# Flamingo block on one Trainium2 core: expert weights mixed by products of 64 rows in pairs, with the shared weights of half the banks added by TensorE instead of GpSimd

## What was changed

- The (expert, i) partitions are ordered so that i of 0 to 7 lies on partitions 0 to 63 and i of 8 to 15 on 64 to 127. One mixing product then takes 64 rows by 128 columns, and two such products, one on each half of the rows, follow each other into two banks. A bank-load is now four values of r for one half of i.
- Bank-loads are dealt out in pairs: two to VectorE, two to ScalarE. VectorE evicts with the addition as before. For those of ScalarE, TensorE first puts the shared weights into the bank with a product of 64 rows by 512 columns (`rows4`, a selection of rows of the identity), and the mixing products accumulate on it.
- GpSimd has no additions in the stage.
- The loads of the experts' weights go in halves of 64 partitions (four transfers for two), and the load of W1 in four transfers for one. Four reductions that build `rows4` are added at the start of VectorE's program.

```diff
-            load(w1n[:, :, :], W1.rearrange("(c p) h -> p c h", p=P), ld_l0)
+            for c in range(FC):
+                load(w1n[:, c, :], W1.rearrange("(v c r) h -> c v r h", c=FC, r=R2)[c], ld_l0)
...
-            sp.dma_start(tw1, TW1.rearrange("e (i r) h -> (e i) r h", r=R1)).then_inc(ld_tw.sem, 16)
-            sp.dma_start(tw2, TW2.rearrange("e (i r) f -> (e i) r f", r=R2)).then_inc(ld_tw.sem, 16)
+            for u, half in enumerate((TOP, LOW)):
+                sp.dma_start(tw1[half], TW1.rearrange("e (u i r) h -> u e i (r h)", u=2, r=R1)[u]).then_inc(ld_tw.sem, 16)
+                sp.dma_start(tw2[half], TW2.rearrange("e (u i r) f -> u e i (r f)", u=2, r=R2)[u]).then_inc(ld_tw.sem, 16)
...
             meet(pool)
-            for n in range(1, MIX, 2):
-                pool.wait_ge(m["m_ev_act"].sem, (n + 1) // 2)
-                nc.gpsimd.tensor_tensor(mixed(n), mixed(n), shared(n), ALU.add).then_inc(added.sem, 1)
...
             meet(act)
-            for n in range(1, MIX, 2):
+            for n in range(MIX):
+                if n // 2 % 2 == 0:
+                    continue
                 act.wait_ge(m["m_mm"].sem, n + 1)
                 nc.scalar.copy(mixed(n), mix_bank(n)).then_inc(m["m_ev_act"].sem, 1)
...
-            nc.vector.reduce_sum(diag16[:, :], ident[:, :].rearrange("p (e i) -> p i e", e=E), AX.X)
+            nc.vector.reduce_sum(diag8[:, :], ident[:, :].rearrange("p (e i) -> p i e", e=2 * E), AX.X)
+            chosen_rows = ident[:, :].rearrange("p (u i r) -> p r i u", u=2, r=R2)
+            for k in range(4):
+                nc.vector.reduce_sum(rows4[:, k, :, :],
+                                     chosen_rows[:, 4 + k, :, :].unsqueeze(1).to_broadcast([P, B, FI // 2, 2]), AX.X)
...
             for n in range(0, MIX, 2):
-                dve.wait_ge(m["m_mm"].sem, n + 1)
-                nc.vector.tensor_tensor(mixed(n), mix_bank(n), shared(n), ALU.add).then_inc(m["m_ev"].sem, 1)
+                own = n // 2 - n // 2 % 2 + n // 2
+                dve.wait_ge(m["m_mm"].sem, own + 1)
+                nc.vector.tensor_tensor(mixed(own), mix_bank(own), shared(own), ALU.add).then_inc(m["m_ev"].sem, 1)
...
-            for k, w in enumerate(steps):
-                n, half = divmod(k, 2)
-                if half == 0 and n >= 8:
-                    evicted = m["m_ev_act" if n % 2 else "m_ev"]
-                    pe.wait_ge(evicted.sem, (n - 8) // 2 + 1)
-                ins = mm(bank[n % 8][:, half * 256:(half + 1) * 256], w, moving, start=True, stop=True)
-                if half:
-                    ins.then_inc(m["m_mm"].sem, 1)
+            for j in range(MIX // 2):
+                by_act = j % 2 == 1
+                if by_act:
+                    for u, half in enumerate((TOP, LOW)):
+                        n = 2 * j + u
+                        if n >= 8:
+                            pe.wait_ge(m["m_ev_act"].sem, evictions(n - 8))
+                        w = w1n[half, j // 2, :] if j < R1 // 4 else w2n[half, (j // 2 - FC) * P:(j // 2 - FC + 1) * P]
+                        mm(bank[n % 8][:, :], w, rows4[half].rearrange("p k b i -> p (k b i)"), start=True, stop=False)
+                for q in range(4):
+                    for u, half in enumerate((TOP, LOW)):
+                        n = 2 * j + u
+                        if q == 0 and n >= 8 and not by_act:
+                            pe.wait_ge(m["m_ev"].sem, evictions(n - 8))
+                        to = bank[n % 8][:, q * P:(q + 1) * P]
+                        ins = mm(to, steps[4 * j + q][half], moving[half], start=not by_act, stop=not by_act or q == 3)
+                        if q == 3:
+                            ins.then_inc(m["m_mm"].sem, 1)
...
             for s in range(NS - 1):
-                pe.wait_ge(m["m_ev_act" if s % 2 else "m_ev"].sem, 13 + s // 2)
+                pe.wait_ge(m["m_ev_act" if s >= 2 else "m_ev"].sem, 13 + s % 2)
                 up(s, s)
...
             pe.wait_ge(m["m_ev"].sem, 16)
-            pe.wait_ge(added.sem, 16)
```

More of the change, by code:

```diff
@@ L107, in flamingo_two_layers @@
         tb2 = sb("tb2", [E + 1, D])
-        spread = sb("spread", [E, E, FI])
-        diag16 = sb("diag16", [P, FI])
+        spread = sb("spread", [E, 2, E, FI // 2])
+        diag8 = sb("diag8", [P, FI // 2])
         hsum = sb("hsum", [P, B])
@@ L164, in flamingo_two_layers @@
         wqv, bqv, gw1 = take(4, D), take(D), take(D)
-        gdiag = take(B, FI)
+        gdiag = take(B, FI // 2)
         wq_parts, wk_parts, wv_parts = (w[:, :].bitcast(F16).rearrange("p (i t e) -> p i t e", i=2, t=2)
@@ L198, in flamingo_two_layers @@
             w.bank = bank[2 * i:2 * i + 2]
+        rows4 = late_region[:, 512:1024].rearrange("p (k b i) -> p k b i", k=4, b=B)
         take = carve(early_region)
@@ L324, in mixed, with evictions @@
             if n < R1 // 2:
-                return mw1[:, 2 * n:2 * n + 2, :, :]
-            c, k = divmod(n - R1 // 2, R2 // 2)
-            return mw2[:, c, 2 * k:2 * k + 2, :, :]
-        def shared(n):
[L331 to L336, removed]
+                part = mw1[:, 4 * (n // 2):4 * (n // 2) + 4, :, :]
+            else:
+                c, k = divmod(n // 2 - R1 // 4, R2 // 4)
+                part = mw2[:, c, 4 * k:4 * k + 4, :, :]
+            return part[:, :, :, FI // 2 * (n % 2):FI // 2 * (n % 2 + 1)]
+        def shared(n):
+            c, k = divmod(n // 2, 2)
+            w = w1T if n < R1 // 2 else w2T[:, c - FC, :]
+            chunk = FI * R2 * c if n < R1 // 2 else 0
+            w = w[:, chunk:chunk + FI * R2].rearrange("p (i r) -> p r i", r=R2)
+            return w[:, 4 * k:4 * k + 4, FI // 2 * (n % 2):FI // 2 * (n % 2 + 1)].unsqueeze(2).to_broadcast([P, 4, B, FI // 2])
         def mix_bank(n):
-            return bank[n % 8][:, :].rearrange("p (k b i) -> p k b i", k=2, b=B)
+            return bank[n % 8][:, :].rearrange("p (k b i) -> p k b i", k=4, b=B)
+        def evictions(n):
+            return 2 * (n // 4) + n % 2 + 1
         def by_batch(t4):
@@ L389, in _ @@
             load(tb2[E:E + 1, :], b2.rearrange("(o f) -> o f", o=1), ld_l0)
-            sp.wait_ge(ld_l0.sem, 16 * 10)
-            sp.dma_start(tw1, TW1.rearrange("e (i r) h -> (e i) r h", r=R1)).then_inc(ld_tw.sem, 16)
-            sp.dma_start(tw2, TW2.rearrange("e (i r) f -> (e i) r f", r=R2)).then_inc(ld_tw.sem, 16)
+            sp.wait_ge(ld_l0.sem, 16 * 13)
+            for u, half in enumerate((TOP, LOW)):
+                sp.dma_start(tw1[half], TW1.rearrange("e (u i r) h -> u e i (r h)", u=2, r=R1)[u]).then_inc(ld_tw.sem, 16)
+                sp.dma_start(tw2[half], TW2.rearrange("e (u i r) f -> u e i (r f)", u=2, r=R2)[u]).then_inc(ld_tw.sem, 16)
             sp.dma_start(wq1[:, :], Wq.rearrange("d h e -> d (h e)")).then_inc(ld_l1a.sem, 16)
@@ L491, in _ @@
                 nc.gpsimd.tensor_tensor(scaled, source, power, ALU.mult).then_inc(added.sem, 1)
-                pool.wait_ge(added.sem, MIX // 2 + n + 1)
+                pool.wait_ge(added.sem, n + 1)
                 nc.gpsimd.tensor_tensor(lo, scaled, hi, ALU.subtract).then_inc(split_lo.sem, 1)
@@ L865, in _ @@
             dve.wait_ge(consts.sem, 3)
-            nc.vector.tensor_copy(spread[:, :, :], ident[0:E, 0:E].unsqueeze(2).to_broadcast([E, E, FI]))
-            nc.vector.reduce_sum(diag16[:, :], ident[:, :].rearrange("p (e i) -> p i e", e=E), AX.X)
+            nc.vector.tensor_copy(spread[:, :, :, :], ident[0:E, 0:E].unsqueeze(1).unsqueeze(3).to_broadcast([E, 2, E, FI // 2]))
+            nc.vector.reduce_sum(diag8[:, :], ident[:, :].rearrange("p (e i) -> p i e", e=2 * E), AX.X)
[3 more added lines that the diff above has]
+                                     chosen_rows[:, 4 + k, :, :].unsqueeze(1).to_broadcast([P, B, FI // 2, 2]), AX.X)
             nc.vector.reduce_sum(quads[:, :], ident[:, :].rearrange("p (j n) -> p n j", j=4), AX.X)
@@ L990, in _ @@
             dve.wait_ge(m["m_rep"].sem, 1)
-            nc.vector.tensor_tensor(gdiag, grep[:, :].unsqueeze(2).to_broadcast([P, B, FI]),
-                                    diag16[:, :].unsqueeze(1).to_broadcast([P, B, FI]), ALU.mult).then_inc(m["m_rep"].sem, 1)
+            nc.vector.tensor_tensor(gdiag, grep[:, :].unsqueeze(2).to_broadcast([P, B, FI // 2]),
+                                    diag8[:, :].unsqueeze(1).to_broadcast([P, B, FI // 2]), ALU.mult).then_inc(m["m_rep"].sem, 1)
             dve.wait_ge(m["m_b1_ps"].sem, 1)
@@ L1022, in _ @@
                         dve.wait_ge(m["m_ev"].sem, 8)
-                        dve.wait_ge(added.sem, 8)
+                        dve.wait_ge(m["m_ev_act"].sem, 8)
                     stage_weights((n - 22) // 2, (n - 22) // 2)
@@ L1490, in turn_gate_weights @@
             def turn_gate_weights():
-                pe.wait_ge(ld_l0.sem, 16 * 10)
+                pe.wait_ge(ld_l0.sem, 16 * 13)
                 pe.wait_ge(a["a_x1T"].sem, 1)
@@ L1522, in _ @@
             pe.wait_ge(m["m_g"].sem, 1)
```

(15 more changed lines are left out.)

## The computation

```python
h = relu(einsum('bsh,oh->bso', x, gate_w1) + gate_b1)
g = (einsum('bso,eo->bse', h, gate_w2) + gate_b2).mean(axis=1)      # 16 x 8
mW1 = W1 + einsum('be,efh->bfh', g, TW1)                            # 16 x 512 x 128
mb1 = b1 + g @ Tb1
mW2 = W2 + einsum('be,ehf->bhf', g, TW2)                            # 16 x 128 x 512
mb2 = b2 + g @ Tb2
u = gelu(einsum('bsh,bfh->bsf', x, mW1) + mb1[:, None, :])
out = einsum('bsf,bhf->bsh', u, mW2) + mb2[:, None, :]
```

## The kernel as it stood

| | us |
|---|---|
| median of 3 runs | 703.5 (702.5 to 704.51) |
| the profiled execution, its own time | 704.32 |
| its span | 702.6 |
| PE busy | 642.9 (92%) |
| DVE busy | 598.7 (85%) |
| ACT busy | 541.9 (77%) |
| POOL busy | 209.9 (30%) |

### Profiler output for the unedited kernel

The page is one execution under the profiler, slowest core; times in us unless marked ns, Lnnn a source line. Parts: engine busy times, 40 slices in busy tenths (PEclk is TensorE's granted clock), DMA queues, the critical chain, the costliest instruction groups (busy, mean ns, idle before and its releaser), DMA issues.

```text
span 702.6 us, 17822 instructions
## 1 busy us (share of the span) xinstructions
PE 642.9 (92%) x6175; PEld 500.0 (71%) x6175; DVE 598.7 (85%) x1809; ACT 541.9 (77%) x1914; POOL 209.9 (30%) x230
## 2 busy tenths in 40 slices
PE   2986999996888999999999999999999999999977
PEld 2883887865565777777767777787767777787746
DVE  3993798977589999999999999999999999989683
ACT  4837255554758989898898889898898889898845
POOL 3531677500211413132221403132221403131211
PEclk9998999998889999999999999999999999999999
DMA  6900025000000000000000000000000000000000
GB/s 174 363 4 0 1 67 174 1 1 2 0 2 1 1 6 0 5 0 4 0 4 4 0 4 0 4 0 4 0 4 4 0 4 0 4 0 4 6 1 8
DMA packets 13588, 15.10 MB, mean 21 GB/s; under 512 B 2130, under 2 KB 10731, under 8 KB 13300
## 3 DMA queue, kind: packets, MB, share of 16 engines
q1 hardware_dynamic: 10612, 13.63, 5.7%
q10 hardware_dynamic: 2944, 1.05, 0.6%
HBM read 13.64 MB, written 1.05 MB: 21 GB/s over the span
## 4 chain that ended last, share of the span: by engine, by line
PE 77%; DVE 9%; issue 5%; ACT 5%; DMA 1%; POOL 1%; ACTq 1%; POOLq 0%; DVEq 0%
PE bank L1807 8%; PE bank L1775 7%; PE bank L1764 6%; PE bank L1638 5%; PE bank L1640 5%; PE bank L1639 5%; PE bank L1691 5%; PE bank L1793 5%; PE bank L1705 4%; PE bank L1698 4%; PE bank L1712 4%; PE bank L1674 2%; PE bank L1540 2%; PE bank L1725 2%; PE bank L1684 2%
## 5 line engine op out<-in xcount | busy, mean ns | idle before, releaser
L508 POOL TENSOR_TENSOR merge_region<-merge_region,late_region 128x512 f32<-128x512 f32 x64 | 71.8, 1121 | 106.6 <-DVE late_region L1221 106.6
L706 ACT ACTIVATE merge_region<-bank,late_region 128x128 f32<-128x128 f32 x256 | 90.1, 391 | 0.1
L523 POOL TENSOR_TENSOR early_region<-early_region,late_region 128x512 f32<-128x512 f32 x32 | 34.4, 1078 | 148.9 <-DVE late_region L1330 148.9
L755 ACT ACTIVATE early_region<-bank,late_region 128x64 f32<-128x64 f32 x256 | 76.7, 336 | 0.1
L437 POOL TENSOR_TENSOR late_region<-late_region,minus_half 128x1 f32<-128x1 f32 (+1 forms) x40 | 26.5, 664 | 133.6 <-DVE late_region L1154 117.9
L1807 PEld LDWEIGHTS bank<-expert_region,early_region 128*128 128x128 f32 x512 | 62.9, 192 | 4.7 <-ACT early_region L773 0.9
L1807 PE MATMUL bank<-expert_region,early_region 128*128 128x128 f32 x512 | 64.0, 275 | 0.4 <-ACT early_region L773 0.4
L1775 PE MATMUL bank<-expert_region,w1n 128*128 128x512 f32 x128 | 63.8, 603 | 0.0
L706 ACT ACTIVATION_READ_ACCUMULATOR merge_region<-bank,late_region 128x1 f32 x256 | 59.1, 231 | 0.0
L755 ACT ACTIVATION_READ_ACCUMULATOR early_region<-bank,late_region 128x1 f32 x256 | 58.6, 229 | 0.0
L1698 PEld LDWEIGHTS bank<-ident,merge_region 128*128 128x128 f32 x256 | 32.9, 146 | 31.0 <-issue 24.2
(11 more groups left out here) (322 smaller groups left out, 1932.4 us busy)
## 6 DMA issues: line engine op xcount, KB each, us to landing
expert_region<-in_L_ffn_TW SPq DMA_DIRECT2D x2, 2048.0 KB, 10.3
x_all<-in_x SPq DMA_DIRECT2D x4, 256.0 KB, 6.3
early_region<-in_ctx ACTq DMA_DIRECT2D x4, 256.0 KB, 7.9
expert_region<-in_L_ffn_w_out SPq DMA_DIRECT2D x1, 1024.0 KB, 13.4
out_x<-w1n SPq DMA_DIRECT2D x16, 64.0 KB, 1.5
wq<-in_L_xattn_Wq SPq DMA_DIRECT2D x1, 512.0 KB
wk<-in_L_xattn_Wk SPq DMA_DIRECT2D x1, 512.0 KB
value_region<-in_L_xattn_Wv SPq DMA_DIRECT2D x1, 512.0 KB
```

The source lines that it names most:

```text
L508: nc.gpsimd.tensor_tensor(part, part, rinv[:, 4 * j:4 * j + 4].unsqueeze(2).to_broadcast([P, 4, S]), ALU.mult).then_inc(t["x_pn"].sem, 1)
L706: ins = nc.scalar.activation(Pm[:, 4 * j + h, :], bank[S_BANK[j]][:, h * S:(h + 1) * S], ACT.Exp, bias=nmx[:, 4 * j + h:4 * j + h + 1], ac ...
L755: ins = nc.scalar.activation(P2[:, g, at], bank[T_BANK[g]][:, at], ACT.Exp, bias=nm2[:, g, h:h + 1], accum_out=den[:, g, h:h + 1])
```

## A guess before measuring

VectorE was taken to bound the mixing stage; shorter copies and 2 us less waiting made 3 to 5 us, of which 3.5 were counted, with later stages keeping their pace. Forecast 700.2 us, range 698.2 to 703.2.

## On the chip

The kernel now needs 0.7% less time.

| | median us | ratio to before, 95% interval |
|---|---|---|
| before, 10 runs beside it | 704.18 (702.5 to 706.86) | |
| after, 10 runs | 699.86 (696.78 to 701.82) | 0.993 (0.9916 to 0.9945) |

The kernel became faster by 0.7%; forecast were 700.2 us. The profiled execution of after took 701.82 us, with a span of 700.1 us; it is the slowest of the ten, so the two spans differ by 2.5 us only.

A forecast was written before the change was run, and what follows sets the result against it.

The forecast's parts named there:

- GpSimd's additions stretching VectorE's small copies: Mixing stage, VectorE: GpSimd's 1.5 us additions seem to lengthen the 9-row copy (1.49 against 0.19 us) and staging copy (1.05 against 0.6).
- The counted 3.5 us: Mixing stage: gain taken from an expected 3 to 5 us, since new waits for pairs take some back.
- The stage ends on VectorE: End of the mixing stage: the first down product at 104.97 us waits for VectorE's last eviction, begun at 103.84.
- by itself this takes nothing off the path: Mixing stage, TensorE: 3 us less work shortens nothing directly, but bank-loads reach VectorE earlier.
- 0.27 us for a pair of 64-row products: Mixing products on TensorE: price per pair on both halves, taken from the attention scores; 64 pairs make 17.5 us.
- 24.5 forecast: TensorE's mixing after the change: 17.5 us of pairs plus 7 us of eight shared pairs at 0.87 us each.
- priced at 27.7 us: TensorE's mixing before the change: 32 bank-loads, with ScalarE getting a bank about every 1.73 us, two bank-loads.
- the feared 0.2 us each: VectorE's evictions in runs of eight elements lengthen by this; with halves not overlapping, about 706 us; slower given 0.07.
- three batches at 1.3 + 0.4 us: Mixing stage, VectorE: saving per staged batch on the 9-row and staging copies once freed from GpSimd, less overlap.
- 0.5 us of the spreading copy: Mixing stage, VectorE: perhaps this much saved on the spreading copy, which took 1.6 us.
- 2 us less waiting: Mixing stage, VectorE: its idling for bank-loads falls from 5 us to some 3 us.
- The loads have slack and the reductions fall into idle time: Ahead of the mixing: loads have 30 us of slack, and four reductions at the start fall into idle time.

## Looking back

### Why the prediction came out right, and where its steps missed

The forecast was 700.2 us against 703.5 measured before, and the measured time is 699.9 against 704.2 beside it: a gain of 4.3 us where 3.3 were forecast. The main cause named, GpSimd's additions stretching VectorE's small copies, is shown, but it is half of the cause: the prediction counted VectorE's saving without asking where TensorE's own chain would end, and that saving alone gives half of the gain. Several sizes were off as well. The stage gained 5.9 us in the traces where 3.5 were counted, and its start, for which nothing was counted, came later by more than 1 us; that the total came so close is in part luck. The counted 3.5 us lead from 703.5 to 700.0 us, not to the 700.2 that was stated.

**Main cause: two things together.** The stage from the first mixing product to the first down product fell from 34.3 to 28.5 us. (1) With GpSimd's sixteen additions of 1.53 us gone, VectorE's copies are short. The spreading copy went from 1.59 to 0.43 us, three staging copies from some 1.05 to 0.60, two 9-row copies from 1.49 to 0.20: 1.2 + 1.4 + 2.6 = 5.2 us of VectorE. Keeping GpSimd busy on a spare tile, with nobody waiting for it, brought the long staging and 9-row copies back and the time to 703.9 us: the ratio to the kernel before was 0.9983 against 0.993, so about three quarters of the gain were gone. (2) TensorE's mixing had to get shorter as well. Taking the additions out of the old kernel made all copies short and gained 0.38% only (702.6 us), since there the first down product waited for TensorE: mixing until 100.2 us, then 2.7 us of up products and 0.4 us of transposes. And the pairs of 64 rows with GpSimd adding the shared weights again, in place of TensorE's products, gave 703.9 us, a ratio of 0.9993. Each half of the change alone brings half of the gain or none.

**What bounds the stage.** "The stage ends on VectorE" was right for the kernel before, and "by itself this takes nothing off the path", said of TensorE's shorter work, held for the pairs alone. The prediction then left TensorE out of the sum, as it had started its last mixing product 4 us before VectorE's last eviction. But behind that product TensorE has the up products of three batches and the transposes, 3.1 us, and VectorE was about to get 5 us faster: the next limit stood 1.5 us behind the old one (with the additions left out of the old kernel the first down product came at 103.43 us instead of 104.97). In the kernel after three chains end within a microsecond: ScalarE's last copies, table load and gelu (102.63 us), TensorE's up products and transposes (102.6), VectorE's last eviction (101.83). Leaving out the shared products shortened the stage by a further 2.1 us, until VectorE ended it again.

**TensorE's size.** The prediction took 0.27 us for a pair of 64-row products, from the attention scores. In the mixing a pair takes 0.22 us (16 products in 1.78 us); the shared pair takes 0.86 us, as forecast (0.87). That makes 64 x 0.22 + 8 x 0.86 = 21 us against 24.5 forecast. Measured were 24.8 us from start to end: the clock was 0.50 from 74.3 to 78 us, which cost about 2 us (the first mixing and shared products took 2.08 and 1.71 us where 0.89 and 0.86 are the rule), and TensorE waited 1.1 us for an eviction. Two misses cancelled. The mixing before had been priced at 27.7 us and took 29.5, its first microseconds at 0.50 too, so TensorE's saving was 4.7 us where 3 were forecast.

**Side by side.** That the pair costs as much as one product was shown by its opposite: with all products on the upper 64 rows the same 16 took 6.82 us at a clock of 0.50, by estimate 3.41 at full clock, against 1.78; and the shared pair, at 0.50 in both traces, took 3.42 us against 1.71. The Trainium skill, TensorEngine Tiling (Array Packing), section Key Properties, says that different tiles can load weights and multiply in parallel; the two runs agree.

**VectorE.** The evictions kept their length (1058 ns before, 1050 with the additions left out, 1078 after) in runs of eight elements, so the feared 0.2 us each didn't come. They and the maxima (1.22 us) were never stretched by GpSimd; only the copies were. The terms listed for VectorE, three batches at 1.3 + 0.4 us, 0.5 us of the spreading copy and 2 us less waiting, add up to 7.6 us, of which 3.5 were counted. Measured were 5.2 us of copies and 1.4 us less waiting (5.2 to 3.8 us), and VectorE's last eviction ended 27.5 us after the first mixing product instead of 34.3. So the cut from 7.6 to 3.5 was the term that was mis-sized. Within it, two 9-row copies were long before and not three, and of the spreading copy the prediction expected 0.5 us and it gave 1.2; beside GpSimd at work in the new kernel that copy took only 0.45 and 0.51 us, so how long it is hangs on when it starts.

The Trainium skill, SBUF — State Buffer, section Who interferes with whom, says that VectorE's copies can enter modes that take a port pair which GpSimd also needs, and that the later of the two then blocks until the other has finished, while reductions, and instructions with at most one SBUF input outside those modes, don't contend. The traces agree in all three: copies are held by less than one addition (0.20 to 1.49 us, an addition being 1.53), maxima and evictions from PSUM are not. That it is this port, and not something else which GpSimd's work occupies, no run here shows.

**The front.** "The loads have slack and the reductions fall into idle time" was right for the reductions: four took 2.1 us, and VectorE's first statistic began at 5.49 instead of 5.05 us, with waits behind it. On the loads it priced only their slack. Between 40 and 60 us the DMA engines were idle before and busy half of their time (0.50, 131 GB/s) after. The Trainium skill, DMA: Bandwidth & Descriptors, section Why a DMA increments its semaphore by 16 and not by 1, says that a transfer uses the largest number of engines, 16 at most, that divides the slowest dimension of both sides; on the DRAM side that dimension is the 8 experts here, which would be 8 engines of 16, and the share of 0.50 agrees. The mixing didn't wait for it: its first product followed the product before it after 0.36 us, as in the kernel before.

The mixing did start later in all six traces with W1 in four transfers (71.6 to 74.8 us) than in the two of the old form (70.6, 70.9). Most of this stands far ahead of the stage: TensorE starts on the second pair of context transfers at 15.3 and 16.1 us in the old form and at 16.4 to 18.1 us in those six, and in all nine traces the mixing starts 54.8 to 56.7 us behind that. In the trace of the kernel after, 2.5 of the 3.7 us are the later context (17.88 against 15.34), and 1.0 us are small products just ahead of the mixing at a clock of 0.57 from 71.0 to 74.3 us (0.60 and 1.71 us against 0.39 and 0.89). TensorE's products on the second pair of context transfers, before and then after:

```profile
15.34 1.97 PE L1436 MATMUL bank<-ident,early_region 128*128 128x128 f32 x8 [0.97 <-DMA early_region<-in_ctx]
...
17.88 1.97 PE L1446 MATMUL bank<-ident,early_region 128*128 128x128 f32 x8 [1.59 <-DMA early_region<-in_ctx]
```

Putting W1's four transfers back into one brought the second pair of context transfers 0.8 to 1.1 us closer to the first, but started the mixing at 72.3 us and left the time at 700.1 us. So of the 5.9 us that the stage gained, some 1 to 3 us seem to be lost ahead of it. Why the context arrives later, through a part of the change or by chance, stays open.

### What to carry to other kernels

When one engine is about to get faster, write down where each other engine's chain to the same point ends, its queued work behind the last shared event included, before calling it "off the path": here the next limit stood 1.5 us behind. GpSimd work that runs beside VectorE's copies between SBUF tiles has a price even if nobody waits for its result; look for small copies that take as long as a GpSimd instruction (9 rows in 1.49 us). Where the reduction dimension is 64, alternating row halves gives two products in the time of one, and that can pay for an addition taken from another engine.

### What the runs showed of the hardware that was not expected

- With all products on one half of the rows the granted clock stayed at 0.50 from 80 to 160 us although TensorE was busy without a gap, and all four executions had the same mean clock of 0.921. In the kernel after, with both halves in use, it was 1.00 from 80 to 100 us. The kernel that used one half only thus paid twice, 86.9 us of stage against 28.5. Whether the rows in use are what kept the clock low, no run here separates from the rest.
- Four products on one half followed by four on the other still overlapped for the most part: 16 in 2.2 us, against 1.78 alternating and an estimated 3.41 on one half at full clock.
- A VectorE copy of 128 by 4 elements took 1.46 us beside a GpSimd addition, against 0.15 us alone.
